# Attention and a top-4 mixture of experts in one kernel: the experts run on blocks of gathered tokens instead of on all tokens

### Which function is being tuned?

```python
# mixture of experts, T = 1024, E = 8, TOP_K = 4, I = 512
router_probs = jax.nn.softmax(x @ router_w, axis=-1)
top_k_probs, top_k_idx = jax.lax.top_k(router_probs, TOP_K)
top_k_probs = top_k_probs / jnp.sum(top_k_probs, axis=-1, keepdims=True)
gates = jnp.zeros((T, E)).at[jnp.arange(T)[:, None], top_k_idx].add(top_k_probs)
h1 = jax.nn.silu(jnp.einsum('th,ehi->eti', x, w1))
h2 = jax.nn.silu(jnp.einsum('eti,eij->etj', h1, w2))
out_e = jnp.einsum('etj,ejh->eth', h2, w3)
out = jnp.einsum('eth,te->th', out_e, gates)
# the block
xn = layernorm(x)
x = x + attention(xn, W_pack, W_o, conv_k, conv_v) + mixture(xn, router_w, w1, w2, w3)
```

### What was edited?

The experts run on blocks of 256 gathered tokens, of the chosen (token, expert) pairs only: 4,096 pairs, in 23 blocks (one fixed block for each expert, and 15 more whose expert number is read from a table computed on the chip; 23 holds every way in which the pairs can be spread, unused slots are zero rows). VectorE computes each pair's slot from counts (TensorE makes the running counts with three small matmuls) in two lead-in steps. GpSimd scatters the normalised rows to DRAM with 32 indirect DMAs, three a step from step 0 on; from step 13 on each block takes two steps (`FIRST`), and 8 normalised row tiles stay in SBUF until then. The block's rows are loaded back, transposed on TensorE and split. The fixed blocks split the weights of all experts in 16 steps and store the low parts to DRAM; the other 15 blocks load low parts from there, and high parts with a DMA on GpSimd's queue that converts the type. Block outputs are copied from PSUM, stored to DRAM, and from step 60 on (`GATHERS`) 32 indirect DMAs, four a step, gather them back per token, where VectorE adds them with their gates. The expert layers' chunk pairs now share a PSUM bank of 512 columns (2 chunks x 256 tokens).

```diff
+SLOTS = 256
+STATIC = EXPERTS
+DYNAMIC = TOP_K * TOKENS // SLOTS - 1
+BLOCKS = STATIC + DYNAMIC
+FIRST = 13
+SCATTERS = 3
+GATHERS = 4
+RING = 8
...
+        def step_no(g, i):
+            return TILES * g + i - FIRST
+        def stage(g, i):
+            j, part = divmod(step_no(g, i), 2)
+            return (j, part) if 0 <= j < BLOCKS else (None, None)
         def mixture(g, i):
-            e, half = (g, 1) if i < TILES // 2 else (g + 1, 0)
-            quarter = i % 4
-            if is_number(g) and g == KV_HEADS - 1 and i >= 2:
-                tile = LAST_OUTPUTS.get(i)
-                return [None, None, tile and ("y", EXPERTS - 1, tile), None]
-            if quarter < 2 and expert_exists(e):
-                return [("h", 2, e, half, 2 * quarter), None, ("h", 2, e, half, 2 * quarter + 1), None]
-            if quarter == 2:
...
+            if step_no(g, i) == -1:
+                return [None, None, ("x", 0), None]
+            if j is None:
+                return [None] * 4
+            if part == 0:
+                ahead = ("x", j + 1) if j + 1 < BLOCKS else None
+                return [("h", 1, j, 0), ("h", 1, j, 1), ahead, ("h", 2, j, 0)]
+            return [("h", 2, j, 1), None, None, ("y", j)]
...
+        def low_on_pool(unit):
+            return unit[2] >= STATIC and unit[3] == 0
+        def gathers(g, i):
+            n = step_no(g, i) - 2 * BLOCKS - 1
+            return range(max(0, n * GATHERS), min(TILES * TOP_K, (n + 1) * GATHERS)) if n >= 0 else range(0)
...
+        def splits_soon(g, i):
+            n = step_no(g, i)
+            if n % 2:
+                e = (n + 1) // 2
+                return [("w1", e, k) for k in range(KC)] if 0 <= e < STATIC else []
+            e = n // 2
+            return [("w2", e, k) for k in (2, 3)] if 0 <= e < STATIC else []
+        def splits_late(g, i):
+            n = step_no(g, i)
+            if n % 2:
+                e = (n + 1) // 2
+                return [("w2", e, k) for k in (0, 1)] if 0 <= e < STATIC else []
+            e = n // 2
+            return [("w3", e, k) for k in range(2)] if 0 <= e < STATIC else []
...
+            def load_low(kind, j):
+                d = j - STATIC
+                if d not in expert_at:
+                    wait(sp, placed, 1)
+                    expert_at[d] = sp.value_load(block_expert[0:1, d:d + 1], min_val=0, max_val=EXPERTS - 1)
+                e = expert_at[d]
+                if kind == "w1":
+                    wait(sp, w1lo_stored, 16 * STATIC)
+                    wait(sp, h_mm, 4 * (j - 1) + 2)
+                    src = w1lo_d[bass.ds(e, 1)].rearrange("a p n -> p (a n)")
+                    sp.dma_start(w1_lo[:, :, :].rearrange("p k i -> p (k i)").bitcast(F32), src).then_inc(w1lo_in, 16)
...
+            def transpose_rows(j):
+                wait(pe, rows_in, 16 * (j + 1))
+                wait(pe, y_copied, j - 1)
+                if j == 0:
+                    wait(pe, placed, 1)
+                for k in range(KC):
+                    for s in range(2):
+                        last = nc.tensor.transpose(y_ps[:, k * SLOTS + s * P:k * SLOTS + (s + 1) * P],
+                                                   rows[:, s, k * P:(k + 1) * P], ident[:, :])
+                last.then_inc(xs_mm, 1)
...
+                    def moving(k):
+                        cols = slice(k % 2 * SLOTS, (k % 2 + 1) * SLOTS)
+                        return h1_hi[:, k // 2, cols], h1_lo[:, k // 2, cols]
+                for m in range(2):
+                    o = h_ps[c][:, m * SLOTS:(m + 1) * SLOTS]
+                    chunk = slice((2 * c + m) * P, (2 * c + m + 1) * P)
+                    for k in range(chunks):
+                        if layer == 2 and c == 0 and m == 0:
+                            if k % 2 == 0:
+                                wait(pe, hlo_done[k // 2], 2 * j + 1)
+                            if d < 0:
+                                wait(pe, w2lo_done, IC * j + k + 1)
+                        hi, lo = moving(k)
+                        nc.tensor.matmul(o, w_hi[:, k, chunk], hi, start=k == 0, stop=False)
+                        nc.tensor.matmul(o, w_hi[:, k, chunk], lo, start=False, stop=False)
+                        last = nc.tensor.matmul(o, w_lo[:, k, chunk], hi, start=False, stop=k == chunks - 1)
                 last.then_inc(h_mm, 1)
...
+                for s in range(2):
+                    o = y_ps[:, s * HIDDEN:(s + 1) * HIDDEN]
+                    for k in range(IC):
+                        if s == 0 and k % 2 == 0:
+                            wait(pe, hlo_done[k // 2], 2 * j + 2)
+                        cols = slice(k % 2 * SLOTS + s * P, k % 2 * SLOTS + (s + 1) * P)
+                        hi, lo = h2_hi[:, k // 2, cols], h2_lo[:, k // 2, cols]
+                        nc.tensor.matmul(o, hi, w3_hi[:, k, :], start=k == 0, stop=False)
+                        nc.tensor.matmul(o, hi, w3_lo[:, k, :], start=False, stop=False)
+                        last = nc.tensor.matmul(o, lo, w3_hi[:, k, :], start=False, stop=k == IC - 1)
...
+            def rank_kept():
+                glink(nc.vector.tensor_scalar(keep[:, :, :], kept[:, :, :], float(TOP_K), None, ALU.is_lt))
+                nc.vector.sem_inc(keep_done, 1)
+                v = wide[0].rearrange(cube, a=TILES, b=EXPERTS)
+                smaller = before.rearrange("p (i j) -> p i j", j=EXPERTS).unsqueeze(1).to_broadcast(box)
+                glink(nc.vector.tensor_tensor(v, keep[:, :, :].unsqueeze(2).to_broadcast(box), smaller, ALU.mult))
+                glink(nc.vector.reduce_sum(order[:, :, :], v, AX_X))
+                glink(nc.vector.tensor_scalar(slot_no[:, :, :], keep[:, :, :], -8.0, 8.0, ALU.mult, ALU.add))
+                glink(nc.vector.tensor_tensor(order[:, :, :], order[:, :, :], slot_no[:, :, :], ALU.add))
+            def place_tokens():
+                number, extra, first, offset, end, base = [per_expert[:, n, :] for n in range(6)]
+                n = TILES * EXPERTS
+                dve.wait_ge(count_mm, 1)
+                totals = y_ps[:, n:2 * n].rearrange("p (t e) -> p e t", t=TILES)
...
+                glink(nc.vector.tensor_scalar(places[:, :], found_no[:, :], -1.0, None, ALU.add))
+                glink(nc.vector.tensor_tensor(product, match, gates[:, :, :].unsqueeze(2).to_broadcast(chosen), ALU.mult))
+                glink(nc.vector.reduce_sum(gate_of[:, :, :], product, AX_X))
...
-            def add_gated(g, i, e, tile):
-                n = TILES * e + tile
-                wait(dve, y_mm, n + 1)
-                wait(dve, y_done, n - TILES + 1)
-                wait(dve, acc_done, TILES * g + i - 2)
-                nc.vector.scalar_tensor_tensor(acc[:, tile, :], y_banks[tile % (TILES // 2)][:, 0:HIDDEN],
-                                               gates[:, tile, bass.ds(e, 1)], acc[:, tile, :],
-                                               ALU.mult, ALU.add).then_inc(y_done, 1)
...
+                    nc.vector.tensor_tensor(lo[:, c, :], unit_sb[:, c, :], hi[:, c, :].bitcast(F32),
+                                            ALU.subtract).then_inc(hlo_done[c], 1)
+            def low_rows(j):
+                wait(dve, xshi_done, j + 1)
+                flat = [x[:, :, :].rearrange("p k s -> p (k s)") for x in (xs_lo, xs_hi)]
+                nc.vector.tensor_tensor(flat[0], y_ps[:, :], flat[1].bitcast(F32), ALU.subtract).then_inc(xslo_done, 1)
+            def combine(g, i, n):
+                t, k = divmod(n, TOP_K)
+                wait(dve, gather_in[n % RING], 16 * (n // RING + 1))
+                wait(dve, combined, n)
+                wait(dve, acc_done, min(UNITS, TILES * g + i - 2))
+                nc.vector.scalar_tensor_tensor(acc[:, t, :], gathered[:, n % RING, :], gate_of[:, t, k:k + 1],
+                                               acc[:, t, :], ALU.mult, ALU.add).then_inc(combined, 1)
...
+            def scatter_rows(n):
+                t, k = divmod(n, TOP_K)
+                if n == 0:
+                    pool.wait_ge(placed, 1)
+                    pool.wait_ge(cleared, 32)
+                nc.gpsimd.indirect_dma_start(xs_d, bass.IndirectOffsetOnAxis(places[:, n:n + 1], 0),
+                                             xn_rows[:, t, :], None).then_inc(scattered, 16)
+            def gather_rows(n):
+                if n == 0:
+                    pool.wait_ge(y_stored[0], 16 * (BLOCKS - BLOCKS // 2))
+                    pool.wait_ge(y_stored[1], 16 * (BLOCKS // 2))
+                wait(pool, combined, n - RING + 1)
+                nc.gpsimd.indirect_dma_start(gathered[:, n % RING, :], None, y_d,
+                                             bass.IndirectOffsetOnAxis(places[:, n:n + 1], 0)).then_inc(gather_in[n % RING], 16)
+            expert_at = {}
+            def cast_weights(kind, j):
+                d = j - STATIC
+                if d not in expert_at:
```

(138 more changed lines are left out.)

346 lines of the change are left out of this document (238 added, 108 removed).

### Where does the old version spend its time?

The page is one execution under the profiler, slowest core; times in us unless marked ns, Lnnn a source line. Parts: engine busy times, 40 slices in busy tenths (PEclk is TensorE's granted clock), DMA queues, the critical chain, the costliest instruction groups (busy, mean ns, idle before and its releaser), DMA issues.

```text
span 649.9 us, 11207 instructions
## 1 busy us (share of the span) xinstructions
PE 623.6 (96%) x3704; PEld 549.0 (84%) x3704; DVE 484.6 (75%) x906; ACT 421.2 (65%) x956; POOL 478.3 (74%) x396
## 2 busy tenths in 40 slices
PE   6899999999999999999999999999999999999986
PEld 6577888898989888898988989889888988889875
DVE  6668587886887768786778868877787867787665
ACT  4856786666767667666766667676666667666631
POOL 3585879777896868868697778968788686975642
PEclk9999999999999999999999999999999999999989
DMA  7320101002010111101111020100211000000001
GB/s 259 138 97 1 58 26 66 33 1 66 18 66 32 34 49 66 33 2 50 33 66 33 2 66 17 66 33 5 79 52 46 1 2 18 1 0 2 1 1 66
DMA packets 23192, 27.31 MB, mean 42 GB/s; under 512 B 1888, under 2 KB 16736, under 8 KB 23136
## 3 DMA queue, kind: packets, MB, share of 16 engines
q1 hardware_dynamic: 23136, 26.60, 12.1%
HBM read 25.55 MB, written 1.05 MB: 41 GB/s over the span
## 4 chain that ended last, share of the span: by engine, by line
PE 79%; DVE 8%; issue 5%; ACT 4%; POOL 1%; DMA 1%; SPq 0%; POOLq 0%; DVEq 0%; ACTq 0%
PE part_ps L519 12%; PE h_ps L615 12%; PE h_ps L617 11%; PE h_ps L616 11%; PE y_ps L642 6%; PE wo_ps L586 6%; PE h_ps L642 6%; PE o_ps L573 6%; PE s_ps L534 2%; PE s_ps L533 2%; PE s_ps L532 2%; PE pt_ps L559 2%; DVE unit_sb L1118 1%; DVE rot L1059 1%; DVE acc L1136 1%
## 5 line engine op out<-in xcount | busy, mean ns | idle before, releaser
L1118 DVE SCALAR_TENSOR_TENSOR unit_sb<-unit_sb,h_ps 128x512 f32<-128x512 f32 x128 | 87.6, 684 | 98.6 <-ACT unit_sb L833 98.6
L1272 POOL TENSOR_TENSOR h_lo<-unit_sb,h_hi 128x512 fp32r<-128x512 f32 x64 | 90.9, 1420 | 45.0 <-ACT h_hi L840 45.0
L840 ACT CAST h_hi<-unit_sb 128x512 fp32r<-128x512 f32 x128 | 79.7, 622 | 55.9 <-DVE unit_sb L1118 54.4
L615 PE MATMUL h_ps<-h_hi,w_hi 128*128 128x512 f32 x256 | 101.2, 396 | 2.5 <-POOL w_lo L1224 2.5
L1264 POOL TENSOR_TENSOR pt_lo<-pt,pt_hi 128x512 fp32r<-128x512 f32 (+1 forms) x62 | 79.7, 1285 | 30.2 <-ACT pt_hi L812 30.2
L803 ACT ACTIVATE st<-st,low 128x128 f32<-128x128 f32 x128 | 50.4, 396 | 78.4 <-DVE low L1049 78.4
L616 PE MATMUL h_ps<-h_lo,w_hi 128*128 128x512 f32 x256 | 100.2, 391 | 0.0
L617 PE MATMUL h_ps<-h_hi,w_lo 128*128 128x512 f32 x256 | 100.1, 391 | 0.0
L833 ACT ACTIVATE unit_sb<-h_ps 128x512 f32<-128x512 f32 x128 | 76.1, 595 | 36.5 <-PE h_ps L617 34.9
L1224 POOL TENSOR_TENSOR w_lo<-w_raw,w_hi 128x512 fp32r<-128x512 f32 x64 | 92.5, 1460 | 1.4 <-ACT w_hi L722 0.9
L1239 POOL TENSOR_TENSOR rot_sin<-swapped,sin_sb 128x512 f32<-128x512 f32 x48 | 62.7, 1307 | 39.5 <-ACT swapped L769 39.5
(11 more groups left out here) (157 smaller groups left out, 1909.0 us busy)
## 6 DMA issues: line engine op xcount, KB each, us to landing
w_raw<-in_L_ffn_w SPq DMA_DIRECT2D x16, 512.0 KB, 3.3
w_raw<-in_L_ffn_w SPq DMA_DIRECT2D x8, 1024.0 KB, 4.9
wa_raw<-in_L_attn_W_pack SPq DMA_DIRECT2D x16, 128.0 KB, 2.4
wa_raw<-in_L_attn_W_pack SPq DMA_DIRECT2D x8, 256.0 KB, 2.6
wo_raw<-in_L_attn_W_o SPq DMA_DIRECT2D x8, 256.0 KB, 2.6
acc<-in_L_attn_hidden SPq DMA_DIRECT2D x4, 256.0 KB, 3.4
out<-acc SPq DMA_DIRECT2D x8, 128.0 KB, 1.8
cos_sb<-in_cos SPq DMA_DIRECT2D x1, 512.0 KB, 5.6
```

The lines of the kernel that those rows point to most:

```text
L615: nc.tensor.matmul(o, w_hi[:, k, cols], x_hi[:, k, toks], start=k == 0, stop=False)
L840: nc.scalar.copy(halves_of(layer)[0][:, c, :], unit_sb[:, c % 2, :]).then_inc(hhi_done, 1)
L1118: nc.vector.scalar_tensor_tensor(unit_sb[:, c % 2, :], unit_sb[:, c % 2, :], 1.0, h_ps[c % 2][:, :], ALU.add, ALU.mult).then_inc(silu_done, 1)
L1272: nc.gpsimd.tensor_tensor(lo[:, c, :], unit_sb[:, c % 2, :], hi[:, c, :].bitcast(F32), ALU.subtract).then_inc(hlo_done[0], 1)
```

### How fast was the old version?

| | before |
|---|---|
| median of 3 runs | 650.72 us (650.62 to 654.35) |
| profiled execution: time, span | 652.58 us, 649.9 us |
| TensorE matmul busy | 623.6 us (96%), 3704 matmuls |
| VectorE busy | 484.6 us (75%), 906 instructions |
| ScalarE busy | 421.2 us (65%), 956 |
| GpSimd busy | 478.3 us (74%), 396 |
| granted TensorE clock, mean | 0.997 |
| DMA | 27.31 MB, mean 42 GB/s |
| chain that ended last | TensorE 79%, VectorE 8%, issue 5%, ScalarE 4% |

### What happened to the run time?

The kernel now needs 21.6% more time.

The changed kernel takes 792.7 us (median of 4 runs, 788.97 to 798.87) against 652.03 us for the kernel before (4 runs, 650.62 to 654.35). The ratio is 1.216 with a 95% interval of 1.206 to 1.227: the change makes the kernel slower by a fifth. The profiled execution took 789.29 us, with a span of 786.9 us.

The account below looks back on a forecast made before the run. TensorE was taken to set the pace where the change acts. The terms gave 651 - 86 + 47 + 25 + 20 + 35 + 5 = 697 us, put at 690 because some waits overlap; range 640 to 740.

Parts of the forecast that it names:

- TensorE's saving: Expert matmuls on TensorE: 357 us before, afterwards 265 plus some 6 of transposes, so 86 us less.
- The flexible blocks: The 15 blocks after the fixed ones: chain from hidden matmul over tanh, product, high and low part barely covered, +20 us.
- the prediction's own base: TensorE in a step with half a block: 5.8 us of expert matmuls, beside 3.9 us in steps without expert work.
- The fixed blocks: The 8 fixed blocks: weight splits in two steps each, 21 us of GpSimd work with attention, +25 us with waits.
- The 13 steps ahead: Steps before the blocks: GpSimd's 4.7 us of attention and three 1 us scatters make 7.5 us, not TensorE's 3.9; +47 us.
- The end: After the last step: wait for the last store, then 32 gathers in series at 1.2 us each, +35 us.
- The lead-in: Start of the kernel: computing the slot numbers lengthens it by 5 us.

### Why was the prediction right or wrong?

The prediction said slower, which is right, and 690 us with a range of 640 to 740, which is too low: the time is 792.7 us, 21.6% above before.

**The main cause.** The change takes an estimated 86 us of matmuls off TensorE, but puts the expert work into 46 of 64 steps, so that a step with half a block holds as much of it as every step did before. Those 46 steps can't get shorter by it. They take 12.08 us each in place of 9.45, which is +121 us of the +137 by which the span grew, and two parts of the 121 were measured by taking them away. In the 15 flexible blocks, which load their expert's weights again, 49 us are one weight DMA that GpSimd issues 8 us too late. In the 8 fixed blocks 27 us are the splits of all experts' weights, done in 16 steps instead of 64. The other 44 us no run removed: with both taken out these steps still take 10.41 us each. The relief itself can show only in the steps without blocks, and there 32 scatters and 32 gathers on GpSimd take 55 us. With these three costs taken out together the kernel took 667.75 us (8 of them for filling weight tiles at the start, which only this run needs), beside 655.29 for the kernel before.

**TensorE's saving, estimated at 86 us from matmul counts.** It bought nothing in steps 13 to 58, as the prediction also said: a step with half a block holds as much expert work as before. It did not show in full anywhere: TensorE's busy time fell by 19.0 us (623.6 to 604.6), and by 54.5 us (to 569.1) with the three costs taken out; at mean granted clocks of 0.90 and 0.94 instead of 1.00 part of the matmuls also took longer. The steps with blocks are in fact heavier. With no weight reload at all TensorE is busy for 9.87 us a flexible step (295.96 / 30) against 9.25 before, and idle for 0.43 against 0.15, together 0.9 us a step. From start to start, over steps 29 to 52, the expert matmuls of a step take 5.6 us before and 6.1 in that run, and the transposes of the gathered rows 0.2. A matmul of 256 columns does take 0.12 us, as predicted, and by the counts only 0.3 us should have come on top (48 x 0.12 and two transposes, against 18 x 0.23 and 12 x 0.12). The rest is waiting, some 0.2 us of it in front of the output layer (6.2 us in 30 steps).

**The flexible blocks, predicted +20 us because the chain from one expert layer to the next is barely covered.** This is the step that failed. The sum had no term for the weights that each flexible block loads again. Against the prediction's own base of 9.7 us of TensorE work a step, 12.02 us a step is +70. Issuing the first layer's load at the start of GpSimd's step instead of its end brought the stretch to 10.39 us a step, +21. That this is so near the predicted 20 is in part luck: 7 of the 21 are TensorE's own longer busy time (297.94 / 30 = 9.93 us a step), and only 14 are waits. The other 49 us were the late issue. That it was bandwidth (133.57 MB instead of 27.31) is refuted: the same bytes in 49 us less, and only 3 us more from dropping them. The load converts the type and stayed on GpSimd's queue in every run. The Trainium skill, page "DMA: Bandwidth & Descriptors", section "SWDGE vs HWDGE vs iDMA", says that a DMA which casts can only be issued from GpSimd; no run here tried another queue.

**The fixed blocks, predicted +25 us because GpSimd would be full with splits.** The mechanism is right in part, the size too low. At 12.18 us a step it is +40 by the same base. With the splits on an eighth of the columns the steps took 10.46 us, so the splits cost 27 us, near the predicted 25. But only 19 of these are GpSimd's low halves (1.16 us a step); ScalarE's casts of the high halves, which the prediction left out, hold the other 9 (0.56 us a step). The 12 us on top are what a step with a block takes over 9.7 us even with small splits.

**The 13 steps ahead, predicted at 7.5 us each for GpSimd's attention work and three scatters.** Steps 3 to 12 take 8.91, which for all 13 would be +65 over TensorE's 3.9 a step instead of +47. That GpSimd sets these steps was right. The scatter was sized at 1 us; in GpSimd's order it takes 1.25, and leaving the scatters out gave back 1.23 us for each. And without scatters a step takes 5.94 us where the prediction had 4.7, GpSimd's busy time alone. GpSimd's average busy time was a floor here: in that run the last chain of these steps runs through ScalarE, VectorE and TensorE as well.

**The end, predicted +35 us for 32 gathers in series at 1.2 us.** It measured +32 (58.7 against 26.5). GpSimd's row of gathers, near the end of the kernel after:

```profile
762.73 0.95 POOL L1559 DMA_INDIRECT xn_rows<-y_rows,places  x1 [0.30 <-issue]
763.98 0.94 POOL L1559 DMA_INDIRECT xn_rows<-y_rows,places  x1 [0.30 <-issue]
765.22 0.95 POOL L1559 DMA_INDIRECT xn_rows<-y_rows,places  x1 [0.30 <-issue]
```

They start 1.25 us apart, near the estimated 1.2. But the sum of 32 of them agrees with the measured time by luck, since they aren't one series at the end. They start at 738 us, between the last attention steps, and with eight buffers GpSimd waits after some of them until one has landed and been added. The last chain holds both, as here behind the gathers above:

```profile
765.22 2.99 DMA xn_rows<-y_rows,places
```

Of the 58.7 us the issue of gathers holds some 16 us, their landings 14 and VectorE's additions 8. Only 18 us came back when the gathers were left out: VectorE's 32 additions stay, and they alone hold some 15 us of the chain there.

**The lead-in, predicted +5 us for the slot numbers.** VectorE's last ranks, gates and slot numbers run from 38.2 to 55.0 us, the slot numbers themselves from 46.7 us on. TensorE is busy around them for 9.15 of 20 us:

```profile
40.00:60.00 20.00, 9.15 (x30) 7.56 (x30) 14.52 (x45) 6.48 (x18) 4.96 (x6) 0.57 0.01 3
```

The start, up to step 3, got shorter by 10.5 us all the same, since the first expert's work left it. But TensorE's busy time there fell by 36.3 us, first the kernel before, then after:

```profile
0.00:94.06 94.06, 84.51 (x436) 68.54 (x437) 65.71 (x132) 60.57 (x127) 59.71 (x54) 1.00 0.29 100
0.00:83.60 83.60, 48.22 (x207) 37.24 (x208) 52.31 (x130) 33.95 (x79) 37.30 (x40) 0.79 0.51 162
```

So at least 26 us came back in it, where the prediction had 5 for the slot numbers and 11 for steps 0 to 2. How much the slot numbers alone cost was not run. The mis-sized terms (+50, +15, +18, -3) make 80 of the 103 us between 690 and 792.7. Of the rest, 7 is the rounding down of the sum from 697 to 690; the other 16 aren't split further, and part of them is in this start.

### What carries over to other kernels?

A saving of work on the busiest engine counts only in the stretches where that engine is the limit and where the work actually leaves. Ask of each step what it holds after the change, before adding up what the kernel as a whole no longer does: here 46 of 64 steps held as much as before. When data must be loaded again in a loop, look where the issuing engine has the DMA in its order: 60 MB of reloading cost 3 us issued early and 52 us issued at the end of a step (360.7 against 308.75). Indirect DMAs have a price per instruction on GpSimd (1.25 us each here), so count them in GpSimd's order, not in bytes, and count their landing (3 us here) where they wait for a buffer.

### What did the runs show of the hardware that wasn't expected?

A lower granted clock of TensorE need not cost time. In steps 3 to 12 of the kernel after TensorE was busy for 58.2 of 89.1 us at a granted clock of 0.76. In the kernel in which only the load of the first layer's weights is issued earlier, steps 3 to 12 had a clock of 0.83 and took as long:

```profile
84.66:173.73 89.07, 54.55 (x269) 44.58 (x268) 54.63 (x95) 39.15 (x102) 71.33 (x68) 0.83 0.16 54
```

In five kernels with the scatters these steps took 89.1 to 89.2 us at clocks from 0.76 to 0.83, so there a lower clock made the matmuls longer but not the steps. Without the scatters TensorE was busy for 44.6 of 59.4 us at 0.94, with nearly the same number of matmuls (267 against 269). One step was longer at a lower clock: with the earlier load, the last step of the fixed blocks took 14.73 us at 0.79, against 10.05 at 1.00 in the kernel after. How much of this is the clock was not separated.

```profile
359.14:373.87 14.73, 11.51 (x69) 10.83 (x68) 10.25 (x13) 6.99 (x17) 7.29 (x8) 0.79 0.69 222
```

In the last two slices of the page, with the last gathers and few matmuls or none, the clock stands at 0.5, which is 1.2 GHz, and in the flexible blocks with the early issue at 0.99. The Trainium skill, page "TensorE: Matmul & The Clock Gate", section "What's actually happening", says that the throttled state is the default and that activity releases it to the full 2.4 GHz; the trace agrees, with 0.99 to 1.00 where TensorE worked with hardly a break, as in steps 13 to 58 of the kernel before.

The converted weight loads of 512 KB landed in a median of 4.4 us in the changed kernel and in 6.5 with the early issue, while that kernel was 49 us faster. Those of 1 MB went the other way, from 8.4 to 6.2 us. The Trainium skill, page "DMA: Bandwidth & Descriptors", section "Anatomy of one DMA — SWDGE (gpsimd) path", gives about 2.0 us plus the bytes at 436 GB/s, an estimate of 3.2 us for 512 KB. The measured landings are longer here, in a stretch that moves about 200 GB/s, and the measurement decides. A landing time costs nothing as long as the wait for it is covered.
